# Shared-expert units moved between the tiles of the expert loop, with registers read tile by tile

## What was changed

The six later units run inside the expert loop: in each of its rounds 1 to 6 one unit is cut into pieces that stand ahead of single tiles (its two input products ahead of tiles 0 and 3 of the round, its output product in halves ahead of tiles 6 and 7, the work of ScalarE and VectorE ahead of tiles 1, 4 and 7). Rounds 7 to 9 form a second loop without such pieces. To make room in PSUM, the two buffers each of the turned tile, the turned hidden tile and the result become one each (`XT`, `HT`, `YT`); the gate-up product keeps two (`GU`), and three banks go to the shared units. So a turn waits until the tile before it has been copied out, no longer the one before that. The batched register reads at the start of a round (ten on TensorE, eight on SyncE) go; each tile reads its own, two on TensorE and one on SyncE. All sixteen batches are combined behind the loop.

```diff
@@ placement and loop @@
+        XT, GU, HT, YT = PS[0], PS[1:3], PS[3], PS[4]
+        SHARED_IN, SHARED_OUT = PS[5:7], PS[7]
...
-            with eng.Fori(1, n // RING) as i:
-                if before:
-                    before(i)
+            with eng.Fori(1, MIXED + 1) as i:
+                for q in range(RING):
+                    if mixed:
+                        mixed(i + EARLY - 1, q)
+                    at(RING * i + q, i, q)
+            with eng.Fori(MIXED + 1, n // RING) as i:
                 for q in range(RING):
                     at(RING * i + q, i, q)
@@ SyncE @@
-                if isinstance(k, int):
-                    first = sp.value_load(tile_row[0:1, 0, bass.ds(k, 1)], min_val=0, max_val=NE * CAP + 128 * (NE - 1))
-                else:
-                    first = loaded_first[p]
+                first = sp.value_load(tile_row[0:1, 0, bass.ds(k, 1)], min_val=0, max_val=NE * CAP + 128 * (NE - 1))
...
-            skewed(sp, [(tile_in, 0)], TILES, load_first)
+            skewed(sp, [(tile_in, 0)], TILES)
@@ VectorE @@
+                def mixed(u, q):
+                    if q in (1, 4):
+                        shared_gated(u, q // 4, SHARED_IN[1])
+                    if q == 7:
+                        shared_end(u, SHARED_OUT)
...
-                dve.wait_ge(h_("x"), EARLY)
-                later_units(shared, two_combined)
                 dve.wait_ge(h_("x"), B // 2)
-                for b in range(B - 2 * EARLY - 2, B):
+                for b in range(B):
                     combine(b)
@@ ScalarE @@
+                def mixed(u, q):
+                    if q in (1, 4):
+                        shared_silu(u, q // 4, SHARED_IN[0])
...
-                skewed(act, [(turn, 0), (silu, 1), (turn_h, 2)], TILES)
-
-                later_units(shared)
+                skewed(act, [(turn, 0), (silu, 1), (turn_h, 2)], TILES, mixed)
@@ TensorE @@
+                def shared_in(u, c, banks):
+                    at_least(pe, h_("h"), 2 * u + c - (0 if banks is SHARED_IN else 1))
                     for k in range(2):
+                        last = mm(banks[k][:, :], shT[:, 2 * k + c, :], x3T[:, bass.ds(512 * u, 512)], start=True, stop=True)
                     last.then_inc(h_("gu_ps"), 1)
...
+                def mixed(u, q):
+                    if q in (0, 3):
+                        shared_in(u, q // 3, SHARED_IN)
+                    if q in (6, 7):
+                        shared_out(u, q - 6, SHARED_OUT)
...
-                    loaded[:] = numbers(pe, tile_row[0:1, 1, bass.ds(RING * i - 3, RING + 2)], NE - 1)
-
-                def expert_of(k, place):
-
-                    if isinstance(k, int):
-                        return pe.value_load(tile_row[0:1, 1, bass.ds(k, 1)], min_val=0, max_val=NE - 1)
-                    return loaded[place]
+                def expert_of(k):
+
+                    return pe.value_load(tile_row[0:1, 1, bass.ds(k, 1)], min_val=0, max_val=NE - 1)
...
-                    at_least(pe, e_("xtT"), k - 1)
-                    tr(PS[p % 2][:, 0:128], xt[p][:, 0:E], ident[:, :]).then_inc(e_("xT_ps"), 1)
+                    at_least(pe, e_("xtT"), k)
+                    tr(XT[:, 0:128], xt[p][:, 0:E], ident[:, :]).then_inc(e_("xT_ps"), 1)
...
-                    at_least(pe, e_("y"), k - 1)
-                    mm(PS[6 + p][:, 0:E], ehT[p][:, :], wd[:, bass.ds(which, 1), :].squeeze(1), start=True, stop=True).then_inc(e_("y_ps"), 1)
-
-                skewed(pe, [(turn, 0), (gate_up, 1), (turn_h, 2), (down, 3)], TILES, load_experts)
-                pe.wait_ge(e_("y"), TILES)
-
-                later_units(shared)
+                    at_least(pe, e_("y"), k)
+                    mm(YT[:, 0:E], ehT[p][:, :], wd[:, bass.ds(which, 1), :].squeeze(1), start=True, stop=True).then_inc(e_("y_ps"), 1)
+
+                skewed(pe, [(turn, 0), (gate_up, 1), (turn_h, 2), (down, 3)], TILES, mixed)
```

More of the change, by code:

```diff
@@ L244, in loop2, with skewed @@
                 body(n - 2 + k, n // 2 - 1, k)
-        def skewed(eng, stages, n, before=None):
+        EARLY = 2
+        MIXED = B // 2 - EARLY
+        def skewed(eng, stages, n, mixed=None):
             most = max(lag for _, lag in stages)
@@ L263, in skewed @@
                 at(k, k // RING, k % RING)
[L265 to L272, removed]
         def loop(eng, body, alone=2):
@@ L402, in tile_in @@
                 wait_apart(sp, (e_("xT_ps"), k - 3), (e_(f"out{p % 4}"), 16 * (2 * i + p // 4 - 1) if not isinstance(i, int) or i > 0 else 0))
-                if isinstance(k, int):
-                    first = sp.value_load(tile_row[0:1, 0, bass.ds(k, 1)], min_val=0, max_val=NE * CAP + 128 * (NE - 1))
-                else:
-                    first = loaded_first[p]
+                first = sp.value_load(tile_row[0:1, 0, bass.ds(k, 1)], min_val=0, max_val=NE * CAP + 128 * (NE - 1))
                 sp.dma_start(xt[p][:, :], xs[bass.ds(first, 128), :]).then_inc(e_(f"in{p % 4}"), 16)
-            loaded_first = []
-            def load_first(i):
-                loaded_first[:] = numbers(sp, tile_row[0:1, 0, bass.ds(RING * i, RING)], NE * CAP + 128 * (NE - 1))
-            skewed(sp, [(tile_in, 0)], TILES, load_first)
+            skewed(sp, [(tile_in, 0)], TILES)
             def rows_back(b):
@@ L820, in _, with shared_gated, shared_end, shared @@
             if "C" in phases:
[L821 to L825, removed]
+                def shared_gated(u, c, bank):
+                    dve.wait_ge(h_("silu"), 2 * u + c + 1)
+                    at_least(dve, h_("y_ps"), u)
+                    v.tensor_tensor(shs[:, c, :], bank[:, :], sgs[:, c, :], ALU.mult).then_inc(h_("h"), 1)
+                def shared_end(u, bank):
                     dve.wait_ge(h_("y_ps"), u + 1)
                     xu = X[:, bass.ds(4 * u, 4), :]
-                    v.tensor_tensor(xu, PS[4 + p][:, :].rearrange("p (t c) -> p t c", t=4), xu, ALU.add).then_inc(h_("x"), 1)
+                    v.tensor_tensor(xu, bank[:, :].rearrange("p (t c) -> p t c", t=4), xu, ALU.add).then_inc(h_("x"), 1)
+                def shared(u):
+                    for c in range(2):
+                        shared_gated(u, c, (SHARED_IN[1], GU[1])[c])
+                    shared_end(u, (SHARED_OUT, HT)[u])
+                def mixed(u, q):
[3 more added lines that the diff above has]
+                        shared_end(u, SHARED_OUT)
                 COUNT, TL, CUM, MET, AHEAD, ONE = range(6)
@@ L858, in _ @@
                 v.tensor_scalar(tile_of[:, 3:4], tile_of[:, 0:1], float(NE - 1), None, ALU.min).then_inc(e_("tile_of"), 1)
-                shared(0, 0, 0)
+                shared(0)
                 dve.wait_ge(e_("map_ps"), 1)
-                v.tensor_copy(tile_row[0:1, :, :], MISC[0:1, 0:256].rearrange("p (i k) -> p i k", i=2)).then_inc(e_("tile_row"), 1)
-                shared(1, 0, 1)
+                v.tensor_copy(tile_row[0:1, :, :], XT[0:1, 0:256].rearrange("p (i k) -> p i k", i=2)).then_inc(e_("tile_row"), 1)
+                shared(1)
                 dve.wait_ge(g_("gate_exp"), 1)
@@ L872, in tile @@
                     p = p % 2
-                    v.tensor_tensor(eh[p][:, :], PS[2 + p][:, ED:2 * ED], sg[p][:, :], ALU.mult).then_inc(e_("h"), 1)
+                    v.tensor_tensor(eh[p][:, :], GU[p][:, ED:2 * ED], sg[p][:, :], ALU.mult).then_inc(e_("h"), 1)
                 def tile_end(k, i, p):
@@ L877, in tile_end @@
                     at_least(dve, e_(f"out{p % 4}"), 16 * (2 * i + p // 4))
-                    v.tensor_copy(ey[p % 4][:, :], PS[6 + p % 2][:, 0:E]).then_inc(e_("y"), 1)
-                skewed(dve, [(tile, 0), (tile_end, 2)], TILES)
+                    v.tensor_copy(ey[p % 4][:, :], YT[:, 0:E]).then_inc(e_("y"), 1)
+                skewed(dve, [(tile, 0), (tile_end, 2)], TILES, mixed)
                 def combine(b):
@@ L1069, in _, with shared_silu @@
                 a_.activation(gate[:, :], topv[:, :, :].rearrange("p t k -> p (t k)"), ACT.Exp, scale=-1.0).then_inc(g_("gate_exp"), 1)
-                def shared(u, i, p):
-                    for c in range(2):
[L1073 to L1078, removed]
+                def shared_silu(u, c, bank):
+                    act.wait_ge(h_("gu_ps"), 2 * u + c + 1)
+                    at_least(act, h_("h"), 2 * (u - 1) + c + 1)
+                    a_.activation(sgs[:, c, :], bank[:, :], ACT.Silu).then_inc(h_("silu"), 1)
+                for u in range(EARLY):
+                    for c in range(2):
+                        shared_silu(u, c, (SHARED_IN[0], GU[0])[c])
+                def mixed(u, q):
+                    if q in (1, 4):
+                        shared_silu(u, q // 4, SHARED_IN[0])
                 def turn(k, i, p):
@@ L1083, in turn @@
                     p = p % 2
-                    a_.copy(xtT[p][:, :], PS[p][:, 0:128]).then_inc(e_("xtT"), 1)
+                    a_.copy(xtT[p][:, :], XT[:, 0:128]).then_inc(e_("xtT"), 1)
                 def silu(k, i, p):
```

(67 more changed lines are left out.)

## The computation

```python
logits = jnp.einsum('btc,ec->bte', x, router_w)
top_vals, top_idx = jax.lax.top_k(logits, TOP_K)          # TOP_K = 2 of 16
gates = jax.nn.sigmoid(top_vals)
w_full = jnp.zeros((N, E)).at[jnp.arange(N)[:, None], sel].add(gw)   # sel, gw: top_idx, gates by row
gu = jnp.einsum('nc,ech->neh', xf, gate_up_w)
gate, up = jnp.split(gu, 2, axis=-1)
out_all = jnp.einsum('neh,ehc->nec', jax.nn.silu(gate) * up, down_w)
moe = jnp.einsum('ne,nec->nc', w_full, out_all).reshape(Bb, Tt, C)
sg = jnp.einsum('btc,sc->bts', x, shared_gate_w)          # 256 shared columns
su = jnp.einsum('btc,sc->bts', x, shared_up_w)
shared = jnp.einsum('bts,cs->btc', jax.nn.silu(sg) * su, shared_down_w)
return moe + shared                                       # x = x + this
```

## The kernel as it stood

| | before |
|---|---|
| median time | 786.98 us (784.88 to 788.69) |
| profiled execution's own time | 775.46 us |
| its span | 772.5 us |
| PE busy | 584.4 us (76%) |
| VectorE busy | 496.1 us (64%) |
| GpSimd busy | 327.6 us (42%) |
| ScalarE busy | 288.4 us (37%) |
| granted TensorE clock, whole span | 0.895 |

### Profiler output for the unedited kernel

The page is one execution under the profiler, slowest core; times in us unless marked ns, Lnnn a source line. Parts: engine busy times, 40 slices in busy tenths (PEclk is TensorE's granted clock), DMA queues, the critical chain, the costliest instruction groups (busy, mean ns, idle before and its releaser), DMA issues. The chain is left out here.

```text
span 772.5 us, 17864 instructions
## 1 busy us (share of the span) xinstructions
PE 584.4 (76%) x5275; PEld 385.8 (50%) x5276; DVE 496.1 (64%) x1390; ACT 288.4 (37%) x812; POOL 327.6 (42%) x628
## 2 busy tenths in 40 slices
PE   4675888888888888778787888874667766787772
PEld 3454666566655665344444444442345544555441
DVE  8564678886788876689988888874322322233367
ACT  2523444454444443244434444332223333334110
POOL 7621423323333332116766757565424555455200
PEclk9776999999999999799989988897887898889997
DMA  5684343344433343522322313120222222222443
GB/s 155 123 296 77 81 70 61 71 81 82 71 61 64 83 80 72 140 65 66 96 63 74 84 53 105 53 69 17 92 56 70 68 69 81 71 78 69 127 122 95
DMA packets 95331, 65.85 MB, mean 85 GB/s; under 512 B 24752, under 2 KB 90624, under 8 KB 95296
## 3 DMA queue, kind: packets, MB, share of 16 engines
q1 hardware_dynamic: 90688, 55.44, 31.0%
q0 software_dynamic: 4608, 9.97, 4.0%
HBM read 20.54 MB, written 17.56 MB: 49 GB/s over the span
## 5 line engine op out<-in xcount | busy, mean ns | idle before, releaser
L573 POOL DMA_INDIRECT expert_out<-ey,xt x80 | 77.3, 967 | 89.9 <-DVE ey L878 68.8
L968 ACT ACTIVATE probs<-ps 128x512 f32<-128x512 f32 x128 | 73.2, 596 | 65.3 <-PE ps L1364 33.0
L630 DVE TENSOR_REDUCE nmax<-ps 128x8 f32<-128x512 f32 x128 | 81.1, 684 | 18.0 <-PE ps L1226 11.3
L873 DVE TENSOR_TENSOR eh<-ps,sg 128x128 f32<-128x128 f32 x80 | 23.3, 292 | 98.0 <-ACT sg L1090 72.7
L549 POOL DMA_INDIRECT expert_in<-xn,sloti x64 | 64.3, 1005 | 27.4 <-issue 14.6
L1195 PE MATMUL ps<-probs,constants 128*32 128x256 f32 x512 | 73.1, 431 | 0.0
L649 DVE RECIPROCAL rden<-ps 128x256 f32<-128x256 f32 x32 | 56.2, 1757 | 18.5 <-PE ps L1195 14.6
L1457 PE MATMUL ps<-wgu,xtT 128*128 x160 | 65.7, 500 | 2.7 <-ACT xtT L1084 1.4
L442 POOL TENSOR_SCALAR veps<-mv 128x2 f32<-128x2 f32 x48 | 10.7, 224 | 118.7 <-issue 84.8
L1450 PE MATMUL ps<-constants,xt 128*128 128x128 f32 x80 | 27.5, 344 | 34.2 <-issue 25.0
L1364 PE MATMUL ps<-qs,ckbd 128*128 128x256 bf16 x128 | 26.4, 315 | 22.2 <-DVE qs L645 10.7
(11 more groups left out here) (207 smaller groups left out, 1411.8 us busy)
## 6 DMA issues: line engine op xcount, KB each, us to landing
qs<-part SPq DMA_DIRECT2D x192, 64.0 KB, 3.4
kbd<-part SPq DMA_DIRECT2D x96, 128.0 KB, 3.9
xt<-expert_in SPq DMA_DIRECT2D x80, 72.0 KB
ck_scr<-wgu SPq DMA_DIRECT2D x6, 512.0 KB, 4.5
ckbd<-ck_scr SPq DMA_DIRECT2D x16, 192.0 KB
expert_in<-zero_rows SPq DMA_DIRECT2D x32, 72.0 KB
wgu<-in_L_ffn_gate_up_w SPq DMA_DIRECT2D x1, 2048.0 KB, 11.7
cvbd<-cvbd_all SPq DMA_DIRECT2D x16, 128.0 KB
```

Of the source, the lines that this page charges most:

```text
L573: pool.indirect_dma_start(ys, bass.IndirectOffsetOnAxis(xt[p][:, E:E + 1].bitcast(I32), 0), ey[p % 4][:, :], None).then_inc(e_(f"out{p % 4 ...
L630: v.tensor_reduce(nmax[:, u, 8 * half:8 * half + 8], bank[:, :].rearrange("p (h k) -> p h k", k=64), AX.X, ALU.max, negate=True).then_inc( ...
L968: a_.activation(probs[:, 2 * i:2 * i + 2, :], P2[i % 2][:, :].rearrange("p (j q) -> p j q", j=2), ACT.Exp, scale=SCALE).then_inc(s("probs" ...
```

## Expected

TensorE's own instruction stream was taken to bound the expert loop. Loop +34 us (6 for plain rounds, 28 for mixed), tail -26 us, batched reads about -1 us gave +7 us: 794 us, range 773 to 811.

## Measured

New time over old: 1.0048, so close to no change.

The changed kernel took 786.56 us, the median of 42 runs (778.69 to 793.46), beside 783.92 us for the kernel before in its 42 runs (774.27 to 791.03). The ratio is 1.0048, with a 95% interval of 1.0028 to 1.0068: slower by about 3.8 us (2.2 to 5.3), where +7 us was forecast. Executions of either kernel fall into a fast and a slow state; the ratio is of fast runs alone, while the two medians, 2.6 us apart, are of all runs, and the profiled execution of the changed kernel is a slow one, 7.7 us above its median. The 786.98 us measured first was the median of three runs only.

The account below looks back on a forecast made before the run.

Parts of the forecast that it names:

- the band of 0.5%: Whole kernel: time within 0.5% of the kernel before, chance 0.13.
- TensorE's instruction stream sets the pace: Expert loop: TensorE's own stream is the limit; each single register read holds it up, a tile taking 2.03 us.
- the tail gives back 26 us: Behind the expert loop: without the six units the stretch shrinks from 55 us to about 29 us.
- the term for the last scatter and the first rows coming back: Behind the loop, ahead of the combination: estimated at about 5 us of the remaining 29 us.
- a unit stays visible with 2.5 us in its round: Rounds with units: of 5.75 us of matmuls 2.5 us remain visible, 19.5 us a round, six costing 28 us more.
- a round without units takes 17 us: Loop rounds without shared work: single reads and computed addresses make about 17 us, three costing 6 us more.
- The 1 us taken off for the batched reads: Start of the loop's rounds: dropping the batched register reads saves about 1 us, turning +8 into +7 us.
- the time rises by 7 us: Whole kernel: loop +34 us, tail -26 us, batched reads about -1 us; 794 us; slower by over 0.5% at 0.55.
- The rival: Expert loop: matmuls wholly inside read waits, rounds 16.2 us, loop +12 us only, about 773 us; faster by over 0.5% 0.32.

## Looking back

### Why the prediction had the direction right and the size too large

The main cause of the outcome: reading the registers one at a time lengthens a round of eight tiles from about 15 us to about 18 us whether shared work is in it or not, and so takes back all that the shorter tail gives. The reads put alone into the kernel before made it 811.07 us, ratio 1.0295, about 23 us more. The changed kernel with its six units left out altogether took 0.9991 of the kernel before, against 1.0048 with them: the units cost about 4.5 us inside the loop. With no reads on TensorE the changed kernel took 0.9706.

The step that failed: the forecast let each unit lengthen its round by 2.5 us and put a round with single reads alone at 17 us. The runs showed about 0.75 us a unit (4.5 us for six) and 18.0 us a round. In the sum the first is some 10 us too much, the second some 9 us too little over nine rounds. They nearly cancel, and so it is luck that the traces (+7.7 us) come near the forecast of +7 us; the runs gave +3.8. The change of +0.48%, with an interval of 0.28 to 0.68%, also lies at the edge of the band of 0.5%, to which the forecast gave its smallest chance, 0.13.

1. That TensorE's instruction stream sets the pace and each single read holds it: right. Between the weight loads of the turn and of the gate-up product lie 0.89 us in the changed kernel and 0.11 us once the read between them is gone. The Trainium skill, page "DMA: Bandwidth & Descriptors", section "Latency and other measured facts", gives a floor of about 600 ns for a `tensor_load` and says that the compiler unrolls fourfold by default to amortize it. If that is the read meant here, the trace agrees ahead of the gate-up product, with 0.67 us more than without the read in the written-out tiles of before (0.78 against 0.11); ahead of the down product less shows, 0.47 us in the changed kernel (0.69 against 0.22).

2. That the tail gives back 26 us: nearly right. From the last tile's turn to the end it was 60.7 us and is 37.5, so 23.2. Combination took the forecast 21 us and the last store 2.3; short was the term for the last scatter and the first rows coming back, put at about 5 us: counted from where the units began before, 5.7 us behind the last tile's turn, it is 8.4 us to the first combination. The tail never held all of the units' 34.5 us of matmuls to give: eight of the sixteen batches were combined between them, and now follow one another at the end.

3. That a unit stays visible with 2.5 us in its round, so that a mixed round takes 19.5 us and six cost 28 us more: this is the term that was mis-sized. Mixed rounds took 18.6 to 19.1 us, one 19.9, and with the units left out the same rounds take 18.0. From the first turn to that of tile 56 it is 128.2 us with the six units and 122.7 without, so about 0.9 us of a unit's 5.75 us of matmuls is visible in the traces, 0.75 by the runs; the rest ran while the stream waited for registers, and at a higher granted clock (0.98 against 0.79 without the units). Against the kernel before, that stretch grew by 19.5 us, from 108.7 to 128.2, where 28 were forecast.

4. That a round without units takes 17 us, three of them 6 us more: too little. The 2.03 us per tile of the written-out tiles became 2.11 us and more with computed addresses, and 2.5 to 2.8 us for the first tile of a round; 23 tiles took 51.6 us, 17.9 us a round, 11.5 more than before. The other half of the gap lies in the kernel before: its last 23 tiles ran at 14.0 us a round, below the mean of 14.9 that the forecast set against them. Terms 3 and 4 are off in opposite directions and nearly cancel: +31.0 us from the first turn to the last, where +33 was forecast. (The 1 us taken off for the batched reads was counted twice, as the 14.9 us held their stops and the 17 us did not.)

5. That the time rises by 7 us: the two traces show +7.7 us in the expert part, the runs +3.8 us. The forecast of 794 us was 7 us on a median that later came out 3 us lower. The traced execution of the changed kernel lies 7.7 us above the median of its own runs, so part of its +7.7 us may be its own. About 1 us of it can be seen, in the round of 19.9 us, where the granted clock stood at 0.52 for 3.3 us. The part ahead of the expert tiles is longer in it too (575.30 us, against 563.00 and 568.45 in the two traces of the kernel before). Why the runs show half of the +7.7 us stays open: the kernel before has 209.4 us for its expert part in a second trace, as in the first, and the changed kernel has no second one.

6. The rival, that the matmuls lie wholly in the waits for reads and the rounds stay at 16.2 us, for 773 us: its first half nearly came true. Its second half did not: rounds with single reads and nothing else take 18.0 to 18.8 us.

7. What the prediction saw only in part: the reads and the units do not add. From the first turn to the last, the reads alone cost 31 us (179.6 us against 148.8), the units and single buffers with batched reads 32 us (180.8), and all together 31 us (179.7). With the reads batched again and the units between the tiles the kernel took 1.0008 of the time before (0.9968 to 1.0047): a round with a unit then takes up to 20.8 us instead of 14.9, with a stop of 2.76 us for the ten reads and, behind it, half of an input product at the lower clock (3.77 us instead of 1.98). The single buffers put alone into the kernel before made it 789.11 us, ratio 1.0042 (0.9987 to 1.0096): they do not explain the longer rounds, but a few us of them are not ruled out. So neither half of the change gains by itself: the units gain a place in the waits that the single reads make, and those waits cost as much as the tail gives.

### What to carry to other kernels

Work that is moved into a loop is hidden only in waits that are there; price it twice, once with the waits and once without, and ask where the waits come from. A wait that the same change brings in is no gain: here 34.5 us of matmuls became nearly free, in a loop that the new waits had made about 31 us longer. To find which of two parts of a change sets the pace, leave one of them out entirely: 4.5 us without the units against 27 us without TensorE's reads settled it.

### What the runs showed of the hardware

A register read that stands by itself on TensorE's stream held the next weight load back by 0.7 to 0.8 us ahead of the gate-up product (0.78 and 0.89 us between weight loads, 0.11 us without) and by 0.5 us ahead of the down product (0.69 us, 0.22 without). As one of ten in a batch it cost 0.2 to 0.3 us (1.86 to 2.85 us of idle time for ten, the turn of the loop included). The batched call also names `skip_runtime_bounds_check_because`, the single one does not; what this has in the difference was not tried. Matmuls put into such waits raised the granted clock of the stretch from 0.79 to 0.98, so that 129 more matmul instructions added only 6 us of busy time. After 2.76 us of idle time a product took 3.77 us at a granted clock of 0.50, instead of 1.98 at 1.00, close to the two to one of the 1.2 and 2.4 GHz levels.
